# A quarter of every second C product of a state-space scan moves from VectorE to GpSimd

### What is the reference?

```python
# D_MODEL = 256, D_INNER = 512, D_STATE = 16, B = 2, L = 2048, float32
xz = jnp.einsum('bld,ed->ble', x, W_in)
x_ssm, z = jnp.split(xz, 2, axis=-1)
xc = silu(causal_dwconv(x_ssm, conv_w, conv_b))
proj = jnp.einsum('bld,ed->ble', xc, W_x)
dt_raw, B_vals, C_vals = proj[..., :1], proj[..., 1:17], proj[..., 17:]
dt = softplus(dt_raw * dt_w[:, 0] + dt_b)
dA = exp(dt[..., None] * A)
dBx = dt[..., None] * B_vals[:, :, None, :] * xc[..., None]
def step(h, inputs):
    dA_t, dBx_t, C_t = inputs
    h = dA_t * h + dBx_t
    return (h, jnp.einsum('bdn,bn->bd', h, C_t))
_, ys = jax.lax.scan(step, h0, (dA, dBx, C_vals))      # over time
y = (ys + xc * D_param) * silu(z)
return jnp.einsum('bld,ed->ble', y, W_out)
```

### What does the change do?

On even n GpSimd multiplies block d = 3 of h by C, and VectorE the blocks 0 to 2. GpSimd reads C not from c_ps but from SBUF rows (cc, a ring of 2) that are broadcast from a DRAM copy of C, stored beside that of B. In GpSimd's order the product of state n - 4 follows bx of index n; collect(n) waits for it ahead of its last block.

```diff
@@ ssm_stage
+    RC = 2
+    SHARE = 2
+    NP = NS // SHARE
...
+        cc = sb("cc", [P, RC, CH])
@@ sync: load_b, store_rows, load_c
-                wait_apart(sp, s_prst, 16 * (c + 1), s_w)
+                wait_apart(sp, s_prst, 32 * (c + 1), s_w)
...
                 sp.dma_start(b_dram[b, :, :], pr[NR:NR + NS, :]).then_inc(s_prst, 16)
+                sp.dma_start(c_dram[b, :, :], pr[0:NS, :]).then_inc(s_prst, 16)
+
+            def load_c(i, b, n):
+                c, k = 2 * i + b, n // SHARE
+                wait_apart(sp, s_prst, 32 * (c + 1), s_w)
+                wait_apart(sp, s_hp, NP * c + k - RC + 1, s_w)
+                sp.dma_start(cc[:, k % RC, :], c_dram[b, n:n + 1, :].partition_broadcast(P)
+                             ).then_inc(s_c[k % RC], 16)
...
+                    if n % SHARE == 0:
+                        load_c(i, b, n)
@@ gpsimd
+            def times_c(c, n):
+                k = n // SHARE
+                wait(pool, s_c[k % RC], 16 * ((NP // RC) * c + k // RC + 1))
+                wait(pool, s_sv, NS * c + n + 1)
+                nc.gpsimd.tensor_tensor(h[:, n % HR, KI - 1, :], h[:, n % HR, KI - 1, :], cc[:, k % RC, :], ALU.mult
+                                        ).then_inc(s_hp, 1)
...
                         bb[:, n % RB, None, :].to_broadcast([P, KI, CH]), ALU.mult).then_inc(s_bx, 1)
+                    if n % SHARE == 0 and n >= BR:
+                        times_c(c, n - BR)
+                    elif n % SHARE == 0 and has_prev:
+                        times_c(c - 1, n - BR + NS)
...
             every_chunk(pool, prologue, chunk)
+            for n in range(NS - BR, NS):
+                if n % SHARE == 0:
+                    times_c(NC - 1, n)
@@ scalar: take_rows
-                wait(act, s_prst, 16 * c)
+                wait(act, s_prst, 32 * c)
@@ tensor
-            def collect(n):
+            def collect(c, n):
                 for d in range(KI):
+                    if n % SHARE == 0 and d == KI - 1:
+                        wait(pe, s_hp, NP * c + n // SHARE + 1)
                     last = nc.tensor.matmul(y_ps[:, d, :], ident[:, :], h[:, n % HR, d, :],
                                             start=False, stop=(n == NS - 1))
@@ vector: times_c
-                nc.vector.tensor_tensor(h[:, n % HR], h[:, n % HR],
-                                        c_ps[:, None, :].to_broadcast([P, KI, CH]), ALU.mult
+                mine = KI - 1 if n % SHARE == 0 else KI
+                nc.vector.tensor_tensor(h[:, n % HR, 0:mine], h[:, n % HR, 0:mine],
+                                        c_ps[:, None, :].to_broadcast([P, mine, CH]), ALU.mult
                                         ).then_inc(s_hc, 1)
```

More of the change, by code:

```diff
@@ L46, in flat, with ssm_stage @@
     return ap.rearrange("p a b -> p (a b)")
-def ssm_stage(nc, x, W_inT, conv_w, conv_b, W_xT, dt_w, dt_b, A_log, D_param, W_outT, x1_dram, b_dram):
+def ssm_stage(nc, x, W_inT, conv_w, conv_b, W_xT, dt_w, dt_b, A_log, D_param, W_outT, x1_dram, b_dram, c_dram):
     B, L, _ = x.shape
@@ L168, in ssm_stage @@
         s_hc = sem("s_hc")
+        s_hp = sem("s_hp")
+        s_c = [sem(f"s_c{k}") for k in range(RC)]
         s_ys = sem("s_ys")
@@ L731, in chunk @@
                     if n > 0:
-                        collect(n - 1)
+                        collect(c, n - 1)
                     elif has_prev:
-                        collect(NS - 1)
+                        collect(c - 1, NS - 1)
             every_chunk(pe, prologue, chunk)
             wait(pe, s_hc, NS * NC)
-            collect(NS - 1)
+            collect(NC - 1, NS - 1)
             pe.wait_ge(s_g, NC)
@@ L2277, in build @@
     b_rows = nc.dram_tensor("b_rows", [2, NS, CH], F32, kind="Internal").ap()
+    c_rows = nc.dram_tensor("c_rows", [2, NS, CH], F32, kind="Internal").ap()
     slots = P * slot_tiles(B * L, a["gateT"].shape[1])
@@ L2283, in build @@
     ssm_stage(nc, a["x"], a["W_inT"], a["conv_w"], a["conv_b"], a["W_xT"], a["dt_w"], a["dt_b"],
-              a["A_log"], a["D_param"], a["W_outT"], x1, b_rows)
+              a["A_log"], a["D_param"], a["W_outT"], x1, b_rows, c_rows)
     with nc.sbuf_tensor("att", [P, B * HP, L // P, 2 * HD], F32) as att:
```

### What did one profiled run look like?

One profiled execution on the slowest core, in us unless ns is written; L12 is line 12 of the kernel. 1 busy time (PEld: TensorE's weight loads), 2 busy tenths in 40 slices (PEclk: granted clock), 3 DMA queues, 4 the chain that ended last, 5 costly groups with the idle time before them and its releaser, 6 DMA issues. The chain is left out here.

```text
span 3505.7 us, 45186 instructions
## 1 busy us (share of the span) xinstructions
PE 2956.6 (84%) x12864; PEld 1137.4 (32%) x12865; DVE 2483.4 (71%) x2786; ACT 1861.5 (53%) x3378; POOL 1017.1 (29%) x548
## 2 busy tenths in 40 slices
PE   5789899889676749999999999999999863899990
PEld 1234343443233402222222222222222153566650
DVE  0699999999995688888888888888888065111113
ACT  3655665666541306777676767676777810222220
POOL 2888877877851210000000000000000035100006
PEclk8999999999988959999999999999999975999995
DMA  1111111111113420111111111100010036111114
GB/s 41 43 48 55 40 49 55 52 42 43 48 33 99 156 60 13 31 31 31 32 31 32 31 32 31 28 22 24 22 31 19 1 115 234 48 46 46 45 36 144
DMA packets 114924, 177.08 MB, mean 51 GB/s; under 512 B 26128, under 2 KB 73872, under 8 KB 114704
## 3 DMA queue, kind: packets, MB, share of 16 engines
q1 hardware_dynamic: 100880, 134.54, 13.0%
q0 software_dynamic: 13824, 39.86, 3.5%
HBM read 129.63 MB, written 44.43 MB: 50 GB/s over the span
## 5 line engine op out<-in xcount | busy, mean ns | idle before, releaser
L1417 DVE TENSOR_REDUCE nmh<-ring 128x2 f32<-128x1024 f32 x1024 | 1205.4, 1221 | 218.9 <-PE ring L1319 218.7
L1303 ACT ACTIVATE prob<-s_ps 128x512 f32<-128x512 f32 x2048 | 1061.4, 602 | 509.4 <-PE s_ps L1344 509.4
L767 DVE TENSOR_TENSOR_SCAN h<-dA,state,bx 128x512 f32<-128x512 f32 x512 | 618.0, 1264 | 116.2 <-ACT dA L606 115.6
L1344 PE MATMUL s_ps<-qs,ks 98*128 98x512 bf16 x2048 | 632.2, 388 | 23.5 <-issue 12.7
L391 POOL TENSOR_TENSOR bx<-u,bb 128x2048 f32<-128x2048 f32 x128 | 578.9, 4527 | 194.1 <-DVE h L767 193.9
L1356 PE MATMUL acc<-prob,vst 128*32 128x512 f32 x4096 | 551.2, 610 | 0.1
L1319 PE MATMUL ring<-k,q 64*128 64x512 bf16 x2048 | 417.0, 404 | 99.3 <-DVE nmh L1417 36.3
L606 ACT ACTIVATE dA<-dt,aneg 128x512 f32<-128x512 f32 x512 | 348.8, 691 | 270.4 <-DVE h L767 270.3
L673 PE MATMUL y_ps<-h,ident 128*128 128x512 f32 x1024 | 482.7, 616 | 1.1 <-DVE h L774 1.1
L1291 POOL COPY vst<-v_all 128x544 f32 (+1 forms) x16 | 10.2, 642 | 1386.2 <-PE acc L1356 1386.2
L1344 PEld LDWEIGHTS s_ps<-qs,ks 98*128 98x128 bf16 x2048 | 154.0, 97 | 647.5 <-ACT prob L1303 450.3
(11 more groups left out here) (218 smaller groups left out, 2395.9 us busy)
## 6 DMA issues: line engine op xcount, KB each, us to landing
bb<-b_rows SPq DMA_DIRECT2D x128, 256.0 KB, 3.2
parts<-part POOLq DMA_DIRECT2D x48, 256.0 KB, 2.8
qs<-parts SPq DMA_DIRECT2D x192, 64.0 KB, 2.2
ks<-parts SPq DMA_DIRECT2D x192, 64.0 KB, 2.2
xt<-slots_in POOLq DMA_DIRECT2D x72, 128.0 KB, 2.3
slots_out<-yt SPq DMA_DIRECT2D x72, 128.0 KB, 1.7
q<-parts SPq DMA_DIRECT2D x128, 64.0 KB, 2.2
k<-parts SPq DMA_DIRECT2D x128, 64.0 KB, 2.2
```

The source lines that it names most:

```text
L767: nc.vector.tensor_tensor_scan(h[:, n % HR, d, :], dA[:, d % 2, :], bx[:, n % BR, d, :], state[:, b, n, d:d + 1], ALU.mult, ALU.add).then_ ...
L1303: nc.scalar.activation(prob[:, k % PR, j, :], s_ps[:, m % SR, :], ACT.Exp, scale=SC).then_inc(s_exp, 1)
L1344: nc.tensor.matmul(s_ps[:, m % SR, :], ks[:, par, hh, t * P:(t + 1) * P], qs[:, par, hh, j * CH:(j + 1) * CH], start=True, stop=True).then ...
L1417: nc.vector.tensor_reduce(nmh[:, :, t, at], ring[:, s, :, :], AX.X, ALU.max, negate=True).then_inc(s_free[s], 1)
```

### How long did it take before?

| | before |
|---|---|
| median of 3 runs | 3506.48 us (3504.53 to 3514.06) |
| profiled execution: its time / its span | 3506.37 us / 3505.7 us |
| busy, share of the span: TensorE / VectorE / ScalarE / GpSimd | 84% / 71% / 53% / 29% |
| DVE scans, L767 | 512 of 1264 ns, 618.0 us |
| DVE C product, L774 | 128 of 2263 ns, 289.7 us |
| GpSimd bx, L391 | 128 of 4527 ns, 578.9 us |
| collect, L673 | 482.7 us |

### What was expected?

VectorE was taken to pace the scan stage, TensorE close behind. The first six chunks lose 8 us, chunks 6 and 7 give 8 back, and 3 us for small waits lead to 3509 us, range 3492 to 3524.

### Faster or slower?

New time over old: 1.0051, so slower.

| | before | changed |
|---|---|---|
| median | 3506.48 us (3501.64 to 3514.06) | 3523.09 us (3522.41 to 3534.82) |
| span of the profiled execution | 3505.7 us | 3521.6 us |

The changed kernel is slower: ratio 1.0051, 95% interval 1.0033 to 1.0069; the medians lie 16.6 us apart. The next stage's first VectorE instruction starts 19.6 us later (1111.59 instead of 1092.00), so all of it arises in the scan stage.

The account below looks back on a forecast made before the run.

Parts of the forecast that it names:

- no change likeliest: Whole kernel: a time within 0.3% of before got chance 0.57, slower 0.27, faster 0.16.
- The forecast for the first six chunks: Scan stage, first six chunks: +1.4 us in each, +8 us together.
- The 3 us added for small waits: Allowance of 3 us on top of the chunk terms, for small waits.
- VectorE saves 34 us of work: VectorE's C products in the scan stage: 8 shrunk by a quarter save 4.2 us per chunk, 34 over 8 chunks.
- GpSimd works without a gap from bx of index 8, and the product of state 10 ends 59.6 us after it: Second half of a chunk: 50.5 + 4.5 + 4 x 1.15 = 59.6 us, the product standing behind bx of index 14.
- Behind it come the last quarter of collect, a convolution and the spread of C, and VectorE's product of state 12 starts 64.2 us after bx of index 8, instead of 61.5: TensorE after the late product: quarter 0.9, convolution 3.4, spread 0.3 us; the stretch grows by 2.7 us.
- The rest of the chunk gives back 2.1 us of VectorE's saving and loses 0.8: Chunk outside the late stretch: 2.1 us gained, 0.8 lost to a late TensorE; with the stretch +1.4 per chunk.
- VectorE sets the pace: Scan stage, first 1090 us: VectorE is busy 116.4 of every 120 us, TensorE close behind with 109.
- The last two chunks give back 8 us: Chunks 6 and 7 lack much of the side work, keep 4.2 us each and give 8 back.
- The forecast rival that TensorE and the rings absorb the late product: Clearly faster case: most of the 34 us stays, about 3480 us; chance of faster 0.16.

### Why the prediction missed the slowdown

The prediction was 3509 us (range 3492 to 3524), no change likeliest; measured were 3523.09 us, 0.5% slower and 1 us inside the range's upper end. The main cause is the wait that the change puts into TensorE's order of work: collect of every even state needs a product that GpSimd does only behind the bx of four indices later, and in the second half of a chunk GpSimd is late with it. With that wait taken away, and a stand-in of nearly the same length in the product's place, the kernel took 3485.14 us, 0.9951 of the kernel before; the changed kernel took 1.0051. Moving GpSimd's product ahead of its bx, with nothing else changed, gave 3494.84 us (0.9979). The forecast for the first six chunks was 8 us lost; 27 were lost. Of these 19 us the late product's own stretch has about half and the rest of the chunk the other half. The 3 us added for small waits had no row behind them. Step by step:

- "VectorE saves 34 us of work": right. Its C products went from 289.7 to 256.1 us.
- "GpSimd works without a gap from bx of index 8, and the product of state 10 ends 59.6 us after it": right. It ended 59.8 us after (519.97 to 579.8), although the product takes 1.27 us and not the 1.15 of the sum.
- "Behind it come the last quarter of collect, a convolution and the spread of C, and VectorE's product of state 12 starts 64.2 us after bx of index 8, instead of 61.5": the mechanism was right, its size too small. It was 64.7 to 66.5 us in the six chunks, and VectorE idled up to 4.3 us for c_ps. The stretch cost 24.8 us over six chunks (sum of the six differences), where 2.7 x 6 = 16 were forecast. Of the 8.8 us missed, about 5 are three chunks at 66.5 instead of 64.8: in all three the convolution behind the wait took 5.29 us, in the other three, and in all six of the kernel before, 3.60. Another 3.3 are chunk 0, where the forecast took the 61.5 us of a middle chunk, while it had 58.7 before.
- "The rest of the chunk gives back 2.1 us of VectorE's saving and loses 0.8": this step failed. From the product of state 12 to the next bx of index 8 it was 58.7, 58.6, 56.9, 59.0 and 58.6 us, against 58.2, 58.0, 58.1, 58.4 and 57.3 before: a loss of 1.8 us over five chunks where 6.5 of gain were in the sum. Four products that are 0.53 us shorter buy nothing there, because TensorE comes out of the stall late with nearly full indices ahead of it, and VectorE gets further waits. In the chunk that was read in full they are 0.61 us for c_ps and 1.19 and 1.73 us for dA, 3.5 us where the kernel before has 1.1. The maker of dA, ScalarE, waits for TensorE's side work: its copies of the projections waited 56.8 us for TensorE in the stage, 36.7 before.
- "VectorE sets the pace": true for half of the saving only. With VectorE's product shrunk and nothing put in its place, the kernel took 3487.72 us, 16.6 us less than before, for 34 us less work. At the indices with a projection TensorE takes 8.03 us from one spread of C to the next, while VectorE, undisturbed, takes 6.9 us for an index with its full product and 6.4 with the smaller one. And with VectorE's full product put back beside the late product on GpSimd, the kernel took 3525.69 us, hardly more than the changed kernel: while GpSimd's row of work and TensorE's lateness set a chunk, a shorter product on VectorE lengthens its waits (for c_ps 24.7 us in the changed kernel, 16.8 in that one).
- "The last two chunks give back 8 us": about right. 27.1 us had been lost at the product of state 12 in chunk 5 (808.12 became 835.24), and 19.6 were left at the end of the stage.
- The forecast rival that TensorE and the rings absorb the late product (3480 us) is refuted by the 33.3 us that TensorE waited for GpSimd. A further rival, that GpSimd's added 81 us of work or the added broadcasts slow the stage by themselves, is not borne out: the kernel with the broadcasts and 66 of the 81 us, but without the wait, took 3485.14 us, the one with neither 3487.72, the same within their intervals.

TensorE did no other matmul while it waited, though the convolution behind the wait does not need GpSimd: it started only at 580.83, behind the awaited quarter at 579.86. GpSimd's product started at 578.56, only behind its bx at 574.07, though its state was ready earlier. The Trainium skill, "TensorE: Matmul & The Clock Gate", in the section "Architectural detail: the array is 16× 32×32, not 1× 128×128", says that TensorE's queue can pull weight loads ahead of running matmuls and that the queues of GpSimd's cores are strictly in order. For GpSimd the trace agrees. On TensorE no weight load passed the wait either: there is none between 576.05 and 579.86.

What stays open: how much of VectorE's saving is left with the late product. The run without it had a stand-in for the product that took 1.03 us instead of 1.27, which makes GpSimd's chain about 1 us shorter in each of six chunks and blurs the comparison by up to 6 us. In these six chunks it took 5 us less than the changed kernel, and 6 us more in the part of the stage behind them.

### What carries over to other kernels?

Work moved to an engine with average idle time is worth what the receiving engine's order allows at the hour when it is needed: write down, for its busiest stretch, when the moved piece ends and who waits for it in order. If a ring lets that engine run several steps ahead, a piece with a near consumer belongs ahead of the piece with the far one; here that order alone was worth the difference between 1.0051 and 0.9979, which is the loss and not yet the whole gain: without any wait for the product it was 0.9951. And count a saving on the pacing engine only up to the second engine's pace: 34 us of work were worth 16.6 us, and in the chunks with the stall nothing that the runs could show.

### What did the runs show of the hardware?

- TensorE's granted clock can fall after a short idle time, and then the idle time costs more than itself. Busy time by stretch in the changed kernel (columns: start:end, length, PE, PEld, DVE, ACT, POOL busy, PEclk, DMA), the first two lines around one wait of 2.80 us, the last two around another of the same length in the next chunk:

```profile
575.00:580.00 5.00, 2.20 (x6) 0.70 (x5) 5.00 (x5) 1.89 (x4) 5.00 (x3) 1.00 0.00 0
580.00:585.00 5.00, 5.00 (x8) 2.08 (x9) 2.21 (x2) 0.71 (x2) 5.00 (x2) 0.66 0.50 158
...
700.00:705.00 5.00, 2.51 (x6) 0.75 (x4) 5.00 (x4) 2.23 (x4) 5.00 (x2) 1.00 0.00 0
705.00:710.00 5.00, 4.69 (x12) 2.17 (x13) 2.66 (x3) 0.90 (x3) 5.00 (x3) 1.00 0.50 135
```

  After the first the clock was 0.66 of full speed on average, a time partly at 1.2 instead of 2.4 GHz, and the convolution took 5.29 us; after the second it stayed at 1.00 and the convolution took 3.60. The Trainium skill, "TensorE: Matmul & The Clock Gate", section "What's actually happening", has just these two levels. The 1.7 us are the difference between chunks of 66.5 and of 64.8 us. Of the five waits of 2.80 to 2.83 us at this place three were followed by a convolution of 5.29 us and two by one of 3.60, so the length of the wait alone does not decide it. Over the stage as a whole the clock was nearly the same: 0.96 on average before, 0.95 in the changed kernel, from 100 to 1060 us.
- GpSimd's and VectorE's float32 work did not slow each other measurably here: with 66 us more on GpSimd the kernel took 3485.14 us, without 3487.72, and a scan of VectorE 1264 ns before and 1265 ns after.
- GpSimd's in-place product with two tiles took 1.27 us for 128x512, the same multiplication with one tile as both inputs and output 1.03 us.
